# First expert tile's rows loaded from their fixed place after the first padding, padding by SP and ACT, expert words read late

## The chip, the cores and the metric

One core of a Trainium2 chip runs the kernel. The metric is the device time of one execution in microseconds, lower is better. Engines are TensorE (PE, with its weight loads as PEld), VectorE (DVE), ScalarE (ACT), GpSimd (POOL) and SyncE (SP, which only issues DMAs here). A "q" behind an engine's name in a row stands for its instruction queue: register loads and operations, branches, waits and the issue of DMAs.

## The reference

Two blocks run one after the other on x of 2 x 1024 rows with 256 columns. The first is a gated cross attention over 77 keys with 16 heads, its result added to x. The second normalizes each of the 2048 rows, chooses one of 8 experts for it, and adds that expert's two layers (256 to 1024, Gelu, 1024 to 256):

```python
scores = jnp.einsum('bsh,he->bse', x, wr) + br
expert_id = jnp.argmax(scores, axis=-1)
h = jax.nn.gelu(jnp.einsum('bsh,ehf->ebsf', x, w1) + b1[:, None, None, :], approximate=False)
y = jnp.einsum('ebsf,efh->ebsh', h, w2) + b2[:, None, None, :]
out = jnp.einsum('ebsh,bse->bsh', y, one_hot)
x = x + jnp.tanh(g_ffn[0]) * out
```

## The kernel before, in words

The first half (to about 194 us) goes through 16 tiles of 128 rows: attention, the sum with x, the router's scores, the choice of an expert, and the rank of each row among the rows of its expert. POOL scatters each finished row (256 values, scale, shift, its number) to its place in `rowbuf` in DRAM, where each expert has a region of CAP = 2176 rows. Expert 0's region begins at row 0.

The rows of one expert need not fill whole tiles. So behind the last row of each expert 128 rows of padding are written (`pad_rows`, with a row number out of bounds). Where they go is in `ptab`, one word for each expert, written by VectorE once TensorE has summed all counts (line 912, `n_ok`, then line 1234). One more padding goes to a fixed place behind all regions (line 468). Of the other eight SP issues those of experts 0 to 2 and ACT those of experts 3 and 4, in hardware loops (lines 471 to 473 and 700 to 702), and POOL issues the last three as indirect DMAs with a table of lane addresses `ppos` (line 1235, lines 585 to 588).

VectorE then works out two tables, each step waiting for the one before: `rtab`, where each of the 23 tiles of the second half begins in `rowbuf` (`rows_ok`, line 1253), and `qtab`, three words in which the experts of all tiles are packed, eight to a word (`tabs_ok`, line 1258). `experts(eng)` loads all three words into registers of an engine.

SP waits for all scatters (`row_free`) and all paddings (`padded`, `pool_padded`), then loads the rows of tiles 0 to 2 (`load_rows`, lines 481 to 485). TensorE fills the time with 80 products that nobody reads (`keep_warm(WARM[7])`, line 913).

The second half is one software pipeline of 23 tiles, step s doing different parts of different tiles on every engine, in an order written out by hand. Tile t is normalized on VectorE (`normal`, line 1267), transposed on TensorE (`turned`, line 924), split into a high part by ACT (line 717) and a low part by VectorE (line 1287), multiplied in step t+2 (line 956), put through Gelu by ACT (line 727), split again by VectorE (line 1306) and POOL (line 595), and multiplied again in step t+4 (line 971). Between, ACT and VectorE split the weights that were not ready in the first half into high and low pieces (lines 397 and 404, pieces 8 to 15, one in each of steps 1 to 9), and SP requests the next piece once one is done (`load_piece`). SP issues the rows of tile s+3 in step s.

In steps 0 and 1 TensorE has only transposes (tiles 0 and 1), and from step 2 on it transposes tile s behind the products of chunks 6 and 7 of step s (line 975).

## Time and profile before

| | before |
|---|---|
| median of 3 runs | 350.96 us (350.77 to 351.61) |
| the profiled execution | 351.02 us, span 349.3 us |
| TensorE busy | 323.5 us, 93% |
| VectorE busy | 259.8 us, 74% |
| ScalarE busy | 217.9 us, 62% |
| GpSimd busy | 158.6 us, 45% |
| mean granted TensorE clock | 0.991 of full speed |

The span runs from the first to the last instruction, and the execution's time is 1.7 us longer. A busy share is an average over stages: the change touches a stretch of some 12 us between the halves (194 to 207 us) and the steps behind it, so the timeline and the chain of that stretch are read, not the averages. Ends of matmuls are modelled; starts are recorded.

### The profile page before, as it was taken

Reading aid. Unit: us, or ns where it says so; the run is one execution under the profiler, and the core shown is the slowest. Engines: PE = TensorE matmul, PEld = TensorE weight load, DVE = VectorE, ACT = ScalarE, POOL = GpSimd, SP = SyncE. Lnnn points to the kernel's source line nnn. Section 1 sums busy time; section 2 is a strip of 40 time slices with the busy share of each in tenths; the row PEclk is TensorE's granted clock in tenths of the full one; section 3 lists DMA queues with packets and bytes.
Section 4 is the critical chain, followed back from the end, with each engine's and each line's share of the span. In section 5 each row is a group of like instructions: output and inputs, shape, how many; then the busy total and the mean of one; then the engine's idle time right before and its main releaser. Section 6 shows DMA issues by size and latency. Waiting matters only on the chain.

```text
span 349.3 us, 9397 instructions
## 1 busy us (share of the span) xinstructions
PE 323.5 (93%) x2953; PEld 259.8 (74%) x2953; DVE 259.8 (74%) x726; ACT 217.9 (62%) x851; POOL 158.6 (45%) x142
## 2 busy tenths in 40 slices
PE   3999998889999999999999869999999999999990
PEld 3898765667778888887887757777778888888850
DVE  2699753798989999989986637899985756657451
ACT  1368478998979999999940128678644444444420
POOL 8153021333545444444443502457864646556451
PEclk9999999999999999999999989999999999999998
DMA  5950150313323341414154425656434343423200
GB/s 193 361 201 1 32 211 0 102 64 124 83 102 85 98 160 39 151 33 152 32 182 161 145 68 176 218 194 200 134 107 138 136 168 110 158 107 136 82 10 0
DMA packets 26387, 42.40 MB, mean 121 GB/s; under 512 B 2985, under 2 KB 20613, under 8 KB 26213
## 3 DMA queue, kind: packets, MB, share of 16 engines
q1 hardware_dynamic: 20805, 34.69, 29.4%
q0 software_dynamic: 2016, 4.63, 3.8%
q10 hardware_dynamic: 3520, 2.49, 2.5%
q8 instruction: 26, 0.43, 0.5%
q14 instruction: 20, 0.16, 0.2%
HBM read 29.56 MB, written 6.34 MB: 103 GB/s over the span
## 4 chain that ended last, share of the span: by engine, by line
PE 73%; ACT 9%; DVE 8%; issue 3%; POOL 2%; SPq 1%; DMA 1%; ACTq 0%; DVEq 0%; POOLq 0%
PE ps L956 19%; PE ps L971 17%; PE ps L827 11%; PE ps L858 9%; ACT WALL L675 6%; PE ps L818 4%; PE ps L797 2%; PE ps L760 2%; PE ps L809 2%; PE ps L924 2%; ACT WALL L397 2%; PE ps L780 1%; ACT pth L659 1%; DVE WALL L1017 1%; PE ps L839 1%
## 5 line engine op out<-in xcount | busy, mean ns | idle before, releaser
L675 ACT ACTIVATE WALL<-ps,nb 128x77 f32<-128x77 f32 x256 | 79.1, 363 | 13.6 <-DVE nb L1155 13.6
L727 ACT ACTIVATE hid<-ps,b1c 128x128 f32<-128x128 f32 x184 | 52.7, 369 | 54.8 <-PE ps L956 54.5
L956 PE MATMUL ps<-fxh,WALL 128*128 128x128 f16 x528 | 82.0, 223 | 0.4 <-issue 0.2
L595 POOL TENSOR_TENSOR hl<-hid,hh 128x1024 f16<-128x1024 f32 x22 | 46.7, 2125 | 58.7 <-DVE hh L1306 58.7
L971 PE MATMUL ps<-WALL,hh 128*128 x184 | 69.1, 380 | 0.8 <-DVE yo L1280 0.8
L574 POOL TENSOR_TENSOR WALL<-WALL,rz 128x1232 f32<-128x1232 f32 x16 | 36.0, 2249 | 68.3 <-DVE rz L1186 68.3
L675 ACT ACTIVATION_READ_ACCUMULATOR WALL<-ps,nb 128x1 f32 x256 | 62.4, 244 | 0.0
L956 PEld LDWEIGHTS ps<-fxh,WALL 128*128 x528 | 49.5, 99 | 10.5 <-issue 3.3
L971 PE MATMUL ps<-WALL,hl 128*128 x184 | 49.9, 273 | 0.0
L858 PE MATMUL ps<-WALL,xth 128*128 128x462 f16 (+1 forms) x192 | 48.5, 336 | 0.4 <-ACT WALL L675 0.4
L827 PE MATMUL ps<-vwh,pth 128*128 128x256 f16 x160 | 43.6, 273 | 0.1
L827 PE MATMUL ps<-vwh,ptl 128*128 128x256 f16 x160 | 43.6, 273 | 0.0
L827 PE MATMUL ps<-vwl,pth 128*128 128x256 f16 x160 | 43.6, 273 | 0.0
L404 DVE SCALAR_TENSOR_TENSOR WALL<-stage,WALL 128x1024 f16<-128x1024 f32 (+1 forms) x22 | 42.9, 1951 | 0.0
L956 PE MATMUL ps<-fxh,w1c 128*128 128x128 f16 x208 | 40.2, 219 | 0.0
L956 PE MATMUL ps<-fxl,w1c 128*128 128x128 f16 x208 | 40.2, 219 | 0.0
L1306 DVE CAST hh<-hid 128x1024 f16<-128x1024 f32 x22 | 15.2, 689 | 28.2 <-ACT hid L727 28.2
L602 POOL DMA_INDIRECT out_dram<-yo,ids x23 | 30.3, 1318 | 8.5 <-issue 5.4
L397 ACT ACTIVATE WALL<-stage 128x2048 f16<-128x2048 f32 (+1 forms) x20 | 32.8, 1641 | 1.8 <-DMA stage<-in_L_ffn_w_dram 1.8
L956 PE MATMUL ps<-fxl,WALL 128*128 128x128 f16 x160 | 32.7, 224 | 0.0
L858 PE MATMUL ps<-WALL,xtl 128*128 128x462 f16 (+1 forms) x96 | 32.3, 336 | 0.0
L1148 DVE TENSOR_REDUCE mx<-ps 128x6 f32<-128x462 f32 (+1 forms) x48 | 27.8, 580 | 1.4 <-PE ps L858 1.4
(149 smaller groups left out, 687.4 us busy)
## 6 DMA issues: line engine op xcount, KB each, us to landing
stage<-in_L_ffn_w_dram SPq DMA_DIRECT2D x16, 1024.0 KB, 5.5
w1c<-WALL SPq DMA_DIRECT2D x13, 512.0 KB, 3.0
rr<-rowbuf SPq DMA_DIRECT2D x23, 130.0 KB, 2.2
WALL<-in_x_dram SPq DMA_DIRECT2D x4, 512.0 KB, 10.9
xr<-in_x_dram ACTq DMA_DIRECT2D x16, 128.0 KB, 2.0
WALL<-in_L_xattn_Wq_dram SPq DMA_DIRECT2D x1, 1024.0 KB, 9.9
WALL<-in_L_xattn_Wv_dram SPq DMA_DIRECT2D x1, 1024.0 KB, 10.9
WALL<-in_L_xattn_Wo_dram SPq DMA_DIRECT2D x1, 1024.0 KB, 12.2
```

Source lines behind the costliest of these rows:

```text
L397: nc.scalar.activation(hi, src, ACT.Copy, scale=(SC_W1, SC_W2)[p % 2]).then_inc(w_hi, 2 // parts)
L404: ins = nc.vector.scalar_tensor_tensor(lo, src, (SC_W1, SC_W2)[p % 2], hi, ALU.mult, ALU.subtract)
L574: pool.tensor_tensor(pv, pv, rz[:, par, :].unsqueeze(2).to_broadcast([P, H, KEYS]), ALU.mult).then_inc(s_nm, 1)
L595: pool.tensor_tensor(hl[:, par, :, :], hid[:, par, :, :], hh[:, par, :, :], ALU.subtract).then_inc(f_hl, 1)
L602: pool.indirect_dma_start(outf[:, :], bass.IndirectOffsetOnAxis(ids[:, t, :], 0), yo[:, t % OUTS, :], None, bounds_check=NTOK - 1, oob_is_ ...
L675: ins = act.activation(probs[:, par, h * KEYS:(h + 1) * KEYS], S[g][:, (h - h0) * KEYS:(h - h0 + 1) * KEYS], ACT.Exp, bias=nb[:, h:h + 1], ...
L727: ins = act.activation(hid[:, par, cc, :], ps[2 + 2 * par + g][:, c * P:(c + 1) * P], ACT.Gelu, bias=b1c[:, bass.ds(e * FC + cc, 1)], scal ...
L827: ins = pe.matmul(bank[:, 0:D], l[:, t % 2, c, :], r[:, t % 2, c, :], start=(c == 0 and i == 0), stop=(c == KC - 1 and i == 2))
L858: ins = pe.matmul(S[g][:, 0:nh * KEYS], l[:, k, xs], r[:, par, k, cols], start=(k == 0 and i == 0), stop=(k == DK - 1 and i == 2))
L956: ins = pe.matmul(dst, w, r[:, par, k, :], start=(k == 0 and i == 0), stop=(k == DK - 1 and i == 2))
L971: ins = pe.matmul(dst, l, part_of(e_out, at, n), start=(c == 0 and i == 0), stop=(c == FC - 1 and i == 1))
L1148: dve.tensor_reduce(mx[:, h0:h0 + nh], S[g][:, 0:nh * KEYS].rearrange("p (h k) -> p h k", k=KEYS), X_AXIS, ALU.max).then_inc(s_mx, 1)
```

## The change

- POOL's three paddings go, and with them `ppos` and `pool_padded`. SP issues those of experts 0 to 2, now written out without a loop and each with a semaphore of its own; ACT issues those of experts 3 to 7 in its loop, which is moved behind its Gelu table load.
- The padding at the fixed place is moved on SP ahead of the weight loads.
- SP loads tile 0 from row 0 of `rowbuf`, without a table word, once all scatters and the first padding have landed. Tiles 1 and 2 wait for their own padding at most (a tile t begins in the region of expert t or an earlier one), and tile 3 for all paddings.
- ACT, TensorE and VectorE load the first word of `qtab` before the pipeline, and the others when they are needed. SP still loads all three at once.
- `keep_warm` runs 34 products, then 4 and 4 around TensorE's second word load, in place of 80.
- Tile 1 is normalized on VectorE in step 1, behind tile 0's low part, in place of step 0, and transposed on TensorE behind chunks 2 and 3 of step 2, in place of step 1.

```diff
--- before.py
+++ after.py
@@ -159,7 +159,6 @@
         vj = sb("vj", [P, NT], F32)
         rtab = sb("rtab", [P, NT], I32)
         ptab = sb("ptab", [P, NE], I32)
-        ppos = sb("ppos", [P, NE], I32)
         gelu_at = sb("gelu_at", [P, 1], F32)
         lane = sb("lane", [P, 1], F32)
 
@@ -205,7 +204,7 @@
         ps = [ctx.enter_context(nc.psum_tensor(f"ps{i}", [P, 512], F32)) for i in range(8)]
         S = ps[0:NB]
         O2 = ps[0]
-        WARM = (10, 7, 4, 4, 10, 4, 10, 80)
+        WARM = (10, 7, 4, 4, 10, 4, 10, 34, 4)
         PT = ps[3:6]
         O = ps[6]
         R = ps[7]
@@ -277,8 +276,8 @@
         w_hi = sem("w_hi")
         w_lo = sem("w_lo")
         pad0 = sem("pad0")
+        pad_of = [sem("pad_of0"), sem("pad_of1"), sem("pad_of2")]
         padded = sem("padded")
-        pool_padded = sem("pool_padded")
         ld_b2 = sem("ld_b2")
         tab = sem("tab")
         tabs_ok = sem("tabs_ok")
@@ -342,11 +341,18 @@
             for s in range(NT + FLAG):
                 body(s, s % 2)
 
-        PAD_SPLIT = (3, 5)
+        PAD_FIRST = 3
         FIRST = 4
 
         def fhas(s, lag):
             return 0 <= s - lag < NT
+
+        def packs_of(eng):
+            regs = {}
+
+            def load_pack(q):
+                regs[q] = eng.value_load(qtab[0:1, q:q + 1], min_val=0, max_val=NE ** DIGITS - 1)
+            return load_pack, lambda t: regs[t // DIGITS] // NE ** (t % DIGITS) % NE
 
         def experts(eng):
             regs = [eng.value_load(qtab[0:1, q:q + 1], min_val=0, max_val=NE ** DIGITS - 1) for q in range(QP)]
@@ -456,6 +462,8 @@
                                  xv[:, i * T // 4:(i + 1) * T // 4, b, :]).then_inc(ld_x[i], 16)
             sp.dma_start(wv_s, wv.rearrange("(k p) n -> p k n", p=P)).then_inc(ld_wv, 16)
             sp.dma_start(wo_s, wo.rearrange("(a p) d -> p a d", p=P)).then_inc(ld_wo, 16)
+            sp.wait_ge(pad0, 1)
+            sp.dma_start(rowbuf[NE * CAP:NE * CAP + P, :], pad_rows[:, :]).then_inc(padded, 16)
             sp.wait_ge(filled, len(fills))
             for p in range(EARLY + 2):
                 load_piece(p)
@@ -464,24 +472,25 @@
             sp.dma_start(b2t[:, :, :].rearrange("p e d -> p (e d)"),
                          b2.rearrange("e d -> (e d)").unsqueeze(0).to_broadcast([P, NE * D])).then_inc(ld_b2, 16)
 
-            sp.wait_ge(pad0, 1)
-            sp.dma_start(rowbuf[NE * CAP:NE * CAP + P, :], pad_rows[:, :]).then_inc(padded, 16)
-
             sp.wait_ge(pads_ok, 1)
-            with sp.Fori(0, PAD_SPLIT[0]) as e:
-                r = sp.value_load(ptab[0:1, bass.ds(e, 1)], min_val=0, max_val=NE * CAP)
-                sp.dma_start(rowbuf[bass.ds(r, P), :], pad_rows[:, :]).then_inc(padded, 16)
-            sp.wait_ge(rows_ok, 1)
+            for e in range(PAD_FIRST):
+                r = sp.value_load(ptab[0:1, e:e + 1], min_val=0, max_val=NE * CAP)
+                sp.dma_start(rowbuf[bass.ds(r, P), :], pad_rows[:, :]).then_inc(pad_of[e], 16)
 
             for i in range(ROWS):
                 sp.wait_ge(row_free[i], 16 * (T // ROWS))
-            sp.wait_ge(padded, 16 * (PAD_SPLIT[1] + 1))
-            sp.wait_ge(pool_padded, 16 * (NE - PAD_SPLIT[1]))
+            sp.wait_ge(pad_of[0], 16)
+            sp.dma_start(rr[:, 0, :], rowbuf[0:P, :]).then_inc(ld_r[0], 16)
+            sp.wait_ge(rows_ok, 1)
 
             def load_rows(t):
                 r = sp.value_load(rtab[0:1, t:t + 1], min_val=0, max_val=NE * CAP)
+                if t < PAD_FIRST:
+                    sp.wait_ge(pad_of[t], 16)
+                elif t == PAD_FIRST:
+                    sp.wait_ge(padded, 16 * (NE - PAD_FIRST + 1))
                 sp.dma_start(rr[:, t % RING, :], rowbuf[bass.ds(r, P), :]).then_inc(ld_r[t % SEMS], 16)
-            for t in range(AHEAD):
+            for t in range(1, AHEAD):
                 load_rows(t)
             sp.wait_ge(tabs_ok, 1)
             expert = experts(sp)
@@ -582,10 +591,6 @@
             deviation(T - 1)
             for tile in range(T - 3, T):
                 scatter(tile)
-            pool.wait_ge(pads_ok, 2)
-            for e in range(PAD_SPLIT[1], NE):
-                pool.indirect_dma_start(rowbuf[:, :], bass.IndirectOffsetOnAxis(ppos[:, e:e + 1], 0),
-                                        pad_rows[:, :], None).then_inc(pool_padded, 16)
 
             def fbody(s, par):
                 if 0 <= s - 2 < NT - 1:
@@ -695,19 +700,19 @@
             for tile in range(T - 3, T):
                 turned_rows(tile)
 
+            act.wait_ge(s_sc, NB * T)
+            act.wait_ge(s_pt, NB * T)
+
+            act.activation(gelu_at[:, :], nhalf[:, 0:1], ACT.Gelu)
             act.wait_ge(pad0, 1)
             act.wait_ge(pads_ok, 1)
-            with act.Fori(*PAD_SPLIT) as e:
+            with act.Fori(PAD_FIRST, NE) as e:
                 r = act.value_load(ptab[0:1, bass.ds(e, 1)], min_val=0, max_val=NE * CAP)
                 act.dma_start(rowbuf[bass.ds(r, P), :], pad_rows[:, :]).then_inc(padded, 16)
-
-            act.wait_ge(s_sc, NB * T)
-            act.wait_ge(s_pt, NB * T)
-
-            act.activation(gelu_at[:, :], nhalf[:, 0:1], ACT.Gelu)
             act.wait_ge(tabs_ok, 1)
 
-            expert = experts(act)
+            load_pack, expert = packs_of(act)
+            load_pack(0)
 
             def fbody(s, par):
                 if fhas(s, 1):
@@ -716,6 +721,8 @@
                     wait(act, f_h, 2 * (t - 1))
                     act.activation(fxh[:, 1 - par, :, :].rearrange("p k m -> p (k m)"), ps[1 - par][:, 0:D],
                                    ACT.Copy).then_inc(f_xh, 1)
+                if 0 < s and s % DIGITS == 0 and s // DIGITS < QP:
+                    load_pack(s // DIGITS)
                 if fhas(s, 2):
                     t = s - 2
                     e = expert(t)
@@ -912,7 +919,11 @@
             pe.matmul(RP, ones[:, :], seen[:, :], start=True, stop=True).then_inc(n_ok, 1)
             keep_warm(WARM[7])
             pe.wait_ge(tabs_ok, 1)
-            expert = experts(pe)
+            load_pack, expert = packs_of(pe)
+            load_pack(0)
+            keep_warm(WARM[8])
+            load_pack(1)
+            keep_warm(WARM[8])
 
             def part_of(e, at, n):
                 return wflat[:, at:at + (NE - 1) * EXP + n][:, bass.ds(e * EXP, n)]
@@ -926,9 +937,10 @@
                     ins.then_inc(f_xt, 1)
 
             def fbody(s, par):
-                if fhas(s, 0) and not fhas(s, 2):
+                if s == 0:
                     for k in range(DK):
-                        turned(s, k)
+                        turned(0, k)
+                    load_pack(2)
                 if fhas(s, 4):
                     e_out = expert(s - 4)
                     if s < FPEEL:
@@ -972,6 +984,8 @@
                                             stop=(c == FC - 1 and i == 1))
                         if c == FC - 1:
                             ins.then_inc(f_y, 1)
+                    if s == 2 and c in (2, 3):
+                        turned(1, c - 2)
                     if fhas(s, 0) and fhas(s, 2) and c in (6, 7):
                         turned(s, c - 6)
                 if s == FPEEL - 1:
@@ -1232,7 +1246,6 @@
             dve.wait_ge(n_ok, 1)
             v = lambda t, a, b: t[:, 0:a * b].rearrange("p (a b) -> p a b", a=a)
             dve.tensor_copy(ptab[:, :], RP).then_inc(pads_ok, 1)
-            dve.tensor_scalar(ppos[:, :], RP, lane[:, 0:1], None, ALU.add).then_inc(pads_ok, 1)
             link(dve.tensor_tensor(v(tA, NE, T), RP.unsqueeze(2).to_broadcast([P, NE, T]), k128[:, :, :],
                                    ALU.is_gt))
             link(dve.tensor_reduce(nt_e[:, :], v(tA, NE, T), X_AXIS, ALU.add))
@@ -1258,7 +1271,8 @@
             dve.tensor_copy(qtab[:, :], qsum[:, :]).then_inc(tabs_ok, 1)
             dve.tensor_scalar(gate_s[:, :], gates[:, 3:4], 1.0 / SC_W2, None, ALU.mult)
             dve.wait_ge(tabs_ok, 1)
-            expert = experts(dve)
+            load_pack, expert = packs_of(dve)
+            load_pack(0)
 
             def normal(t):
                 r = rr[:, t % RING, :]
@@ -1281,12 +1295,16 @@
                                              rr[:, t % RING, 0:D], ALU.mult, ALU.add).then_inc(f_yo, 1)
                 if s == 0:
                     normal(0)
+                if 0 < s and s % DIGITS == 0 and s // DIGITS < QP:
+                    load_pack(s // DIGITS)
                 if fhas(s, 1):
                     t, r = s - 1, rr[:, (s - 1) % RING, :]
                     dve.wait_ge(f_xh, t + 1)
                     dve.tensor_tensor(fxl[:, 1 - par, :, :].rearrange("p k m -> p (k m)"), ps[1 - par][:, 0:D],
                                       fxh[:, 1 - par, :, :].rearrange("p k m -> p (k m)"),
                                       ALU.subtract).then_inc(f_xl, 1)
+                if s == 1:
+                    normal(1)
                 if s - 1 in AT_FSTEP:
                     low_of_piece(AT_FSTEP[s - 1])
                 if fhas(s, 1):
@@ -1297,7 +1315,7 @@
                                              b2t[:, :, :].rearrange("p e d -> p (e d)")[:, bass.ds(expert(t) * D, D)],
                                              gates[:, 3:4], r[:, 0:D], ALU.mult, ALU.add).then_inc(f_pre, 1)
                     dve.tensor_copy(ids[:, t, :], r[:, D + 2:D + 3]).then_inc(f_id, 1)
-                if s + 1 < NT:
+                if 1 <= s < NT - 1:
                     normal(s + 1)
                 if 0 <= s - 2 < NT - 1:
                     t = s - 2
```

## Rows read from the trace of the kernel before

**Rows 1.** The page, busy time, share of the span and instructions of each engine

```profile
PE 323.5 (93%) x2953; PEld 259.8 (74%) x2953; DVE 259.8 (74%) x726; ACT 217.9 (62%) x851; POOL 158.6 (45%) x142
```

**Rows 2.** Waits of TensorE, VectorE, ScalarE, 207 to 349 us: total, times, longest

```profile
PE ps L971 <- DVE yo L1280: 0.8, 1, 0.8
...
DVE hh L1306 <- ACT hid L727: 28.2, 15, 2.4
...
ACT hid L727 <- PE ps L956: 54.5, 38, 1.9
```

**Rows 3.** Timeline of TensorE, 194 to 207.5 us: start, duration, what, idle before

```profile
194.43 8.89 PE L844 MATMUL ps<-ones 128*128 128x256 bf16 x80
205.46 0.44 PE L924 MATMUL ps<-ident,xnf 128*128 128x128 f32 x2 [2.14 <-DVE xnf L1267]
206.45 0.69 PE L924 MATMUL ps<-ident,xnf 128*128 128x128 f32 x2 [0.56 <-DVE xnf L1267]
207.03 0.28 PE L956 MATMUL ps<-fxh,WALL 128*128 128x128 f16 x1
```

**Rows 4.** The chain of waits, 194 to 206 us: start, duration, what

```profile
194.96 0.48 SPq L472
...
199.64 2.28 DMA rowbuf<-pad_rows
...
202.81 0.36 SPq L483
...
203.95 2.01 DMA rr<-rowbuf
```

**Rows 5.** Timeline of ScalarE, 190 to 206 us

```profile
195.92 2.41 ACTq L702 DMA_DIRECT2D rowbuf<-pad_rows  x2
198.55 1.28 ACT L707 ACT_TABLE_LOAD   x1 [7.29 <-issue]
...
205.93 0.38 ACT L717 ACTIVATE fxh<-ps 128x256 f16<-128x256 f32 x1 [5.88 <-PE ps L924]
```

**Rows 6.** Landings: first padding, last scatter, a weight piece, all row loads (L483)

```profile
rowbuf<-pad_rows SPq DMA_DIRECT2D x1, 130.0 KB, 3.3
rowbuf<-row,pos POOLq DMA_INDIRECT x1, 2.8
...
stage<-in_L_ffn_w_dram SPq DMA_DIRECT2D x1, 1024.0 KB, 5.5
...
DMA to landing us min/median/max: 2.0/2.2/5.5
```

**Rows 7.** Word loads and ScalarE's issues by line: count, ns min/median/max, first and last start

```profile
L701 ACTq TENSOR_LOAD <-ptab x2: 469/658/846, 195.0 to 196.7; - x2
L702 ACTq DMA_DIRECT2D rowbuf<-pad_rows x2: 359/387/415, 195.9 to 198.0; - x2
L352 ACTq TENSOR_LOAD <-qtab x3: 403/545/645, 198.7 to 200.3; - x3
L482 SPq TENSOR_LOAD <-rtab x23: 262/268/281, 202.1 to 304.9; - x23
```

**Rows 8.** Timeline of VectorE and GpSimd, 204 to 214 us

```profile
204.99 0.41 DVE L1267 TENSOR_SCALAR xnf<-rr 128x256 f32<-128x256 f32 x1 [6.27 <-DMA rr<-rowbuf]
208.76 2.28 DVE L404 SCALAR_TENSOR_TENSOR WALL<-stage,WALL 128x2048 f16<-128x2048 f32 x1
213.61 2.12 POOL L595 TENSOR_TENSOR hl<-hid,hh 128x1024 f16<-128x1024 f32 x1 [13.78 <-DVE hh L1306]
```

**Rows 9.** The chain of waits, 210 to 218 us

```profile
210.90 0.20 PE ps L924
...
217.15 0.39 PE ps L971 x2
```

**Rows 10.** Work by stretch: length, engines' busy time and instructions, granted clock, DMA share

```profile
206.30:206.40 0.10, 0.00 (x0) 0.00 (x0) 0.10 (x2) 0.10 (x2) 0.00 (x0) 0.78 0.53 187
209.70:209.80 0.10, 0.10 (x4) 0.10 (x3) 0.10 (x1) 0.00 (x0) 0.00 (x0) 0.66 0.68 239
```

More of the change, by code:

```diff
@@ L696, in _ @@
                 turned_rows(tile)
-            act.wait_ge(pad0, 1)
-            act.wait_ge(pads_ok, 1)
-            with act.Fori(*PAD_SPLIT) as e:
-                r = act.value_load(ptab[0:1, bass.ds(e, 1)], min_val=0, max_val=NE * CAP)
-                act.dma_start(rowbuf[bass.ds(r, P), :], pad_rows[:, :]).then_inc(padded, 16)
             act.wait_ge(s_sc, NB * T)
@@ L707, in _ @@
             act.activation(gelu_at[:, :], nhalf[:, 0:1], ACT.Gelu)
+            act.wait_ge(pad0, 1)
+            act.wait_ge(pads_ok, 1)
+            with act.Fori(PAD_FIRST, NE) as e:
+                r = act.value_load(ptab[0:1, bass.ds(e, 1)], min_val=0, max_val=NE * CAP)
+                act.dma_start(rowbuf[bass.ds(r, P), :], pad_rows[:, :]).then_inc(padded, 16)
             act.wait_ge(tabs_ok, 1)
-            expert = experts(act)
+            load_pack, expert = packs_of(act)
+            load_pack(0)
             def fbody(s, par):
```

## The prediction, made before the changed kernel was run

> **What bounds the kernel now.** I read the page first. TensorE is busy for 93% of the span [rows 1], so the question is where the other 7% lies, and whether the change touches it. The second view is the table of waits of TensorE after 207 us: over the whole second half the only wait of note is one of 0.8 us [rows 2]. So whatever moves the first expert matmul (line 956) earlier moves the end by nearly as much, unless a new wait opens behind it. The third view is the timeline of TensorE over the seam between the two halves [rows 3]: 80 keep-warm products run to 203.3, tile 0 is transposed at 205.46, tile 1 at 206.45, and the first real product starts at 207.03. The chain [rows 4] says why so late: the sum of counts is there by 194.9, SP then loads the first padding address (194.96) and issues three paddings one by one, the last of them lands at 201.9, and only then are the rows of tiles 0 and 1 requested; tile 1's land at 205.96. ScalarE [rows 5] issues two paddings, loads the Gelu table, and converts tile 0 at 205.93, 1.10 us ahead of the first product.
>
> **Part 1: tile 0's rows early.** SP's paddings no longer run in a loop, and the load of tile 0 (fixed address, no table word) waits for the first padding only, and for all scatters. The first padding was issued at 195.94 and landed in at most 3.3 us [rows 6], so by 199.2. The last scatter started at 195.08 and took about 2.8 [rows 6], so by 198. Behind the third padding: a static issue of SP costs 0.77 us beside its word load (two row loads: one issued at 202.81, the next one's transfer recorded from 203.95, so issued near 203.85, with a word load of 0.27 between [rows 4, 7]). With word loads of 0.66, the median of ScalarE's loads of the same table [rows 7], the second and third paddings start at 197.4 and 198.8, the third ends at 199.15, and tile 0's load goes out at about 199.3. With the 2.2 us of a row load [rows 6] it lands at 201.5 where it landed at 204.99. VectorE's 0.41 [rows 8] and TensorE's 0.44 [rows 3] make it transposed at 202.4. SP's next two loads (1.05 us apart) follow at 200.4 and 201.5. If this were the only limit, ScalarE would convert tile 0 at 202.4, and the first product would start 1.10 later, at 203.5: 3.5 us earlier than now.
>
> **Part 2: five paddings on ScalarE's queue.** POOL's three indirect paddings go, SP keeps three, and ScalarE gets five in place of two, all of them ahead of its conversion of tile 0. What is queued behind them is line 717, and TensorE's first product waits for that, so this is the path. Two issues took 2.41 us from the start of the first to the end of the second, an issue being 0.39 [rows 5, 7]: the pitch is 2.02, of which 0.85 was the second word load, so 1.2 us are loop and issue. The word load is what I must size for the later three. On ScalarE it took 0.47 and 0.85 (the paddings) and 0.40 to 0.65 (the expert words); on SP in the quieter time after 202 it took 0.26 to 0.28 [rows 7]. The quick end is 0.27 each, the slow end 0.85 each. I take 0.6, 0.45 and 0.35, since DVE, PE and SP load words as well until about 203, and fewer toward the end. Issues then start at 195.9, 197.95, 199.75, 201.4 and 202.95; the last ends at 203.35. The gap from the second issue's end (198.33) to the next instruction was 0.2 [rows 5], and the one expert word now needed costs 0.35 and some 0.25 of register work: line 717 can start at 204.15 instead of 205.93. Adding 1.10, the first product starts at 205.25, a gain of **1.8 us**. Slow loads (0.85 each, and for the expert word) put line 717 at 206.0, a gain of nothing; quick ones (0.27) at 203.3, a gain of 2.6. Tile 0 is ready 1.7 us before ScalarE is, so what SP costs is hidden.
> The Trainium skill (DMA: Bandwidth & Descriptors, Latency and other measured facts) gives a floor of about 600 ns for such a load. The trace agrees for ScalarE (medians 0.55 and 0.66) and not for SP, whose 23 loads took 0.26 to 0.28 [rows 7]. By that floor the three later loads and the expert word would cost 0.65 us more than I take, an estimate from that page, and the time would be 350.4.
>
> **Part 3: what leaves at no price.** The Gelu table load (1.28) and its activation move ahead of the paddings, into the idle time of ScalarE after 191.3; they were under the wait for rows before, and would cost 1.5 on the path if they had stayed behind five paddings. The table of lane addresses (0.22 of VectorE) goes. One of three words is loaded first on VectorE, TensorE and ScalarE; on VectorE and TensorE that was hidden and stays hidden (ready at 199.5 against rows at 201.5), on ScalarE it saves two loads of about 0.8 with their register work, which the sum above already has. Later words (steps 8 and 16) cost 0.3 to 0.85 on engines that wait for others in most steps, ScalarE 1.4 us on average in 38 waits, VectorE 1.9 in 15 [rows 2]: nothing. Were that cover gone they would cost up to 0.85 each. Keep-warm falls from 80 to 34 + 4 + 4: 38 products fewer, 4.2 us at the pitch of 0.11 [rows 3], so TensorE's warm stretch ends near 200.8 and not 203.3, ahead of the first product by 4.45 us (now 3.7).
>
> **Part 4: tile 1's transposes inside tile 0's products.** They used to run while TensorE waited for tile 0's low part. Now they stand between products. At full clock the first of a pair costs 0.20 in the chain [rows 9], so a pair 0.3 to 0.4; at half clock up to twice that. I take **0.45 us lost**. With it tile 1's conversion on ScalarE can't start before chunk 3 is done, about A+3.2 (A is the first product), so VectorE's weight piece behind tile 1's low part (now at 208.76, A+1.7, lasting 2.28 [rows 8]) starts at about A+3.9. VectorE then still has some 1.0 us of small work and the cast of tile 0's hidden values, and ends at A+7.9; POOL's 2.12 us [rows 8], which now start at A+6.6, end at about A+10.0. TensorE wants it at 217.15, which is A+10.1 [rows 9], now A+10.5 with the transposes. That is covered with 0.4 us to spare. The next weight piece is requested 2 us later, and a piece takes 5.5 us to land [rows 6], so a stall may come two steps on. I put 0.1 us on all of this, between 0 and 1.
>
> **The clock.** It fell at 206.35 and rose at 209.75 [rows 10], between its two levels of 2.4 and 1.2 GHz: 2.7 us of products ran at half speed, which cost 1.35 us. Before it fell TensorE had been nearly idle since 203.3. After the change the idle time begins earlier and is 0.7 us longer, so a fall is likely as well; how much of the work then runs slowly can't be read from one case. Bounds: no fall gives 1.35 back; a slow stretch that begins at A = 205.25 and still ends at 209.75 holds 4.5 us of work, costs 2.25, and so takes 0.9 more. I take no difference.
>
> **The sum**, against the profiled execution (351.02, span 349.3, so 1.7 outside the span; the median of the runs is 350.96, so both can be used): 1.8 - 0.45 - 0.1 = 1.25 us less, **349.8 us**. The tile load of tile 3, which waits for all paddings (the fifth issued at 202.95 lands at 205.7), comes at 208.2 and is wanted near 212: hidden.
>
> **Rivals.**
> *ScalarE's queue is quicker than I take.* With 0.27 per word the first product is at 204.4: 2.6 - 0.55 = 2.05 us less, 348.9; with the clock not falling, 347.6. For it: SP's 23 loads. Against it: no load of ScalarE was under 0.40.
> *The gain is given back at the seam.* The longer slow stretch costs 0.9 (350.7), or word loads at 0.6 cost 0.65 (350.4). For it: TensorE is idle longer just before. The Trainium skill (TensorE: Matmul & The Clock Gate, What's actually happening) says that throttled is the default and activity releases it; the trace agrees, 0.50 until 209.7 and 1.00 after. By that rule alone the earlier end of keep-warm speaks against the change, for the same 0.9.
> *Slower.* The five paddings cost ScalarE what they saved: if each word takes 0.85 (the one contended load seen), line 717 starts at 206.0, no earlier than now. The transposes (0.45) then stand alone, and the later conversion of tile 1 makes POOL's result late at step 4 and the weight piece late two steps on, up to 1 us. It decides from word loads of about 0.75 on average, and gives 351.5 to 352.5. Against it: the later loads run when two other engines have finished theirs.
> *The change doesn't do what it says:* a first padding or scatter that lands more than 1.7 us late would put tile 0 behind ScalarE again. The latest landing of a padding was 3.3, which is already in the sum; I give it no chance of its own beyond a share of the second rival.
>
> **How the numbers follow.** My forecast, 349.8 (own range 349.2 to 350.3), 0.46; quicker queue or clock 0.18; given back at the seam 0.24; slower 0.12. About 0.3% (1.05 us, so 349.9 and 352.0) is what can be told from no change. Faster: 0.18 and two thirds of 0.46, 0.49; slower by that much: a little over half of the slower case and a tail, 0.10; within: the rest, 0.41. The range leaves out the quick end with no fall of the clock and the worst of the slower case: 348.5 to 351.5.
>
> **What would show it.** Tile 0's rows landing near 201.5 (part 1). Five issues on ScalarE's queue from 195.9 to 203.3, line 717 within 0.5 us of 204.15 and after TensorE's transposes by over 1 us (part 2). First product near 205.25. TensorE's transposes of tile 1 between products, and no wait of its own at step 4 (part 4). Granted clock 0.50 for some 2.7 us of work. Wrong: line 717 directly behind tile 0's transposes (the rows then bound), a new wait of TensorE on POOL's or VectorE's results, or a slow clock from the first product on for 4 us.

## The result, and the profile of the changed kernel

The changed kernel takes 348.69 us, median of 5 runs (347.66 to 349.21), against 350.96 (350.77 to 351.61). The ratio is 0.9924, with a 95% interval of 0.9907 to 0.9941: faster by 0.6 to 0.9%. The forecast was 349.8. Its sign held, and the outer range (348.5 to 351.5) holds the time, but the forecast's own range (349.2 to 350.3) does not: the gain is nearly twice what the sum gave. The profiled execution took 348.69, with a span of 347.0 where it was 349.3.

TensorE's timeline over the seam, which answers to [rows 3] (columns as there):

```profile
194.20 3.87 PE L851 MATMUL ps<-ones 128*128 128x256 bf16 x34
199.43 1.28 PE L851 MATMUL ps<-ones 128*128 128x256 bf16 x8 [1.35 <-issue]
201.58 0.44 PE L935 MATMUL ps<-ident,xnf 128*128 128x128 f32 x2 [0.87 <-DVE xnf L1281]
204.81 0.29 PE L968 MATMUL ps<-fxh,WALL 128*128 128x128 f16 x1 [2.79 <-DVE fxl L1303]
```

Tile 0 is transposed at 201.58, and TensorE then stands still for 2.8 us until the first product at 204.81 (207.03 before). ScalarE's timeline and SP's, which answer to [rows 5]:

```profile
195.70 7.26 ACTq L711 DMA_DIRECT2D rowbuf<-pad_rows  x5
203.71 0.38 ACT L722 ACTIVATE fxh<-ps 128x256 f16<-128x256 f32 x1 [11.16 <-issue]
```

```profile
195.55 2.79 SPq L478 DMA_DIRECT2D rowbuf<-pad_rows  x3
198.53 0.34 SPq L483 DMA_DIRECT2D rr<-rowbuf  x1
199.88 7.31 SPq L492 DMA_DIRECT2D rr<-rowbuf  x5
```

The five issues end at 202.96 and the conversion follows at 203.71. Its transposes had been ready since 202.02, so ScalarE's queue was late by 1.7 us, as the prediction had it. SP sent for tile 0's rows at 198.53 (forecast 199.3).

The chain of waits from there on, which answers to [rows 9], with products of steps 2 and 3 in it (a piece of the chain runs to the end of its last product, about 0.2 us behind that product's start):

```profile
204.81 2.10 PE ps L968 x18
206.91 0.21 PE ps L935
...
210.28 2.94 PE ps L968 x42
213.22 0.20 PE ps L935
```

And work by stretch, which answers to [rows 10] (the third number from the end is the granted clock):

```profile
205.00:209.00 4.00, 4.00 (x38) 3.85 (x37) 1.23 (x5) 1.88 (x5) 0.00 (x0) 0.50 0.36 100
209.50:213.00 3.50, 3.50 (x54) 3.12 (x51) 2.93 (x5) 2.70 (x5) 0.48 (x1) 1.00 0.15 19
```

The clock was down to 1.2 GHz from about 202.6 to 209.4, so 4.6 us of products ran at half clock, where it had been 2.7 us. That is one of the signs of being wrong that the prediction named ("a slow clock from the first product on for 4 us"). All the same the second half did not get longer. To read this and all the experiments, three moments of each profile are enough: **T**, when VectorE writes the table of padding addresses (line 1248 of the changed kernel, 1234 of the one before); **A**, the first product of the second half; **B**, the first product of step 4's second matmul (line 983). Before, B is at 217.04, in the changed kernel at 214.79; what lies behind B is the span less that.

| | T | T to A | A to B | B to the end | median us |
|---|---|---|---|---|---|
| before | 194.61 | 12.42 | 10.01 | 132.26 | 350.96 |
| changed | 194.38 | 10.43 | 9.98 | 132.21 | 348.69 |
| e1 POOL pads three again | 194.28 | 9.26 | 10.42 | 132.24 | 347.90 |
| e2 SP pads two, late | 194.79 | 8.46 | 9.92 | 132.53 | 347.16 |
| e3 tile 1's transposes ahead again | 194.71 | 10.31 | 9.92 | 131.96 | 348.63 |
| e4 20 more keep-warm products | 194.44 | 10.18 | 9.97 | 132.01 | 348.35 |
| e5 e4, fixed addresses for tiles 0 and 1 | 195.10 | 10.45 | 8.56 | 132.59 | 348.13 |
| e6 tile 0's rows late again | 194.99 | 15.26 | 10.28 | 131.97 | 354.05 |
| e7 ScalarE loads three words ahead | 194.38 | 11.18 | 9.94 | 132.00 | 349.98 |
| e8 ScalarE's paddings written out | 195.19 | 8.65 | 9.94 | 131.92 | 347.33 |
| e9 table load behind the paddings | 194.82 | 10.92 | 9.98 | 131.98 | 349.39 |
| e10 paddings dealt out anew | 194.55 | 8.96 | 9.96 | 133.53 | 347.76 |
| e11 e10, tile 1 ahead, tile 0 fixed, warm | 194.85 | 9.76 | 8.10 | 132.19 | 346.06 |
| e12 e8, tile 0 fixed, warm | 194.75 | 8.70 | 8.55 | 132.00 | 345.61 |

The kernel before, measured beside them, gave medians of 350.95 (e1 to e4), 351.35 (e5 to e8), 351.25 (e9 to e11) and 351.28 (e12). T closes work that no experiment's edit touches (the change itself moves only the issue of one padding ahead of it), and it moves by 0.9 us from profile to profile. So I count 0.23 of the 2.3 us between the two spans as no gain of the change; 1.99 came between T and A, 0.03 between A and B and 0.05 behind B. B to the end lies within 131.9 and 132.3 in eleven of the fourteen profiles; the other three (e2, e5, e10) are taken up below.

### The profile page after: what moved, and what is told of

Same layout as the page of the kernel before. It is cut to its first block, busy times and chain, and to the rows that moved or that the text cites. A ratio compares the mean times of both kernels' runs of the same rounds, so it can differ in the third digit from the quotient of the medians.

```text
span 347.0 us, 9327 instructions
## 1 busy us (share of the span) xinstructions
PE 320.5 (92%) x2915; PEld 257.2 (74%) x2915; DVE 259.5 (75%) x725; ACT 217.2 (63%) x851; POOL 155.7 (45%) x139
## 4 chain that ended last, share of the span: by engine, by line
PE 69%; ACT 9%; DVE 9%; DMA 3%; issue 3%; ACTq 2%; POOL 2%; SPq 1%; DVEq 0%; POOLq 0%
PE ps L968 19%; PE ps L983 17%; PE ps L834 11%; PE ps L865 10%; ACT WALL L680 6%; PE ps L825 4%; DMA WALL<-in_x_dram 3%; PE ps L804 2%; PE ps L816 2%; DVE bst L1057 2%; ACT WALL L403 2%; PE ps L935 1%; ACTq L710 1%; ACT pth L664 1%; DVE WALL L1031 1%
```

## The experiments

**Is ScalarE's queue the last limit ahead of A?** e1 gives POOL its three paddings back (with their table of lane addresses), e2 moves two of ScalarE's five to SP, behind the loads of tiles 1 and 2.

```diff
 e1
-with act.Fori(PAD_FIRST, NE) as e:
+with act.Fori(PAD_FIRST, 5) as e:
+pool.wait_ge(pads_ok, 2)
+for e in range(5, NE):
+    pool.indirect_dma_start(rowbuf[:, :], bass.IndirectOffsetOnAxis(ppos[:, e:e + 1], 0), pad_rows[:, :], None)
 e2
-with act.Fori(PAD_FIRST, NE) as e:
+with act.Fori(PAD_FIRST, 6) as e:
 for t in range(1, AHEAD):
     load_rows(t)
+for e in range(6, NE):
+    r = sp.value_load(ptab[0:1, e:e + 1], ...)
+    sp.dma_start(rowbuf[bass.ds(r, P), :], pad_rows[:, :]).then_inc(padded, 16)
```

> The changed kernel, with one part undone: POOL issues the last three paddings again, ScalarE two. Theory Q (ScalarE's padding queue is the last limit ahead of the first product, the rows of tile 0 are ready 1.7 us earlier): ScalarE is free at about 199, its conversion of tile 0 follows TensorE's transposes at 202.05 and not 203.71, the first product starts near 203.15 and not 204.81; the time falls by 1.65 us to about 347.0. Rival R (rows or clock are the limit, the queue only looks like it): the first product stays near 204.8 or what is gained there is lost behind it, time 348.7.

> The changed kernel, with two of ScalarE's five paddings moved to SP behind its loads of tiles 1 and 2. Theory Q: ScalarE is free 3.2 us earlier, at 200.5; limit is then tile 0's transposes at 202.05, first product near 203.15, time about 347.0; the load of tile 3 waits for SP's last padding (lands near 206.5) and is hidden. Rival W (the late paddings hold up tile 3 and the weight pieces behind it on SP): the gain is lost in steps 4 to 6, time 348 to 349.

Measured: 347.90 (ratio to before 0.991, 0.9891 to 0.9929) and 347.16 (0.9887, 0.9868 to 0.9906); 347.0 was expected of both. ScalarE's timeline of e1 and then of e2:

```profile
195.61 2.40 ACTq L719 DMA_DIRECT2D rowbuf<-pad_rows  x2
202.44 0.38 ACT L730 ACTIVATE fxh<-ps 128x256 f16<-128x256 f32 x1 [9.99 <-PE ps L943]
```

```profile
196.11 4.02 ACTq L715 DMA_DIRECT2D rowbuf<-pad_rows  x3
202.15 0.38 ACT L726 ACTIVATE fxh<-ps 128x256 f16<-128x256 f32 x1 [9.19 <-PE ps L939]
```

The conversion now waits for TensorE's transposes ("<-PE") and not for its own queue. T to A falls by 1.2 and 2.0. Theory Q is confirmed. e1 got less for two reasons: its first loaded row tile took 3.0 us to land and not 2.2 as in e2, and A to B grew to 10.42, which is taken up with e5. In e2 a part of rival W shows as well. ScalarE waited 2.6 us for a weight piece and TensorE then 0.5, and B to the end is 132.53:

```profile
216.22 1.91 ACT L404 ACTIVATE WALL<-stage 128x2048 f16<-128x2048 f32 x1 [2.60 <-DMA stage<-in_L_ffn_w_dram]
219.06 0.23 PE L972 MATMUL ps<-fxh,WALL 128*128 128x128 f16 x1 [0.48 <-issue]
```

The three runs with two paddings behind the rows on SP (e2, e10, e11) are the only experiments in which TensorE has such a wait in the steps right behind B, of 0.5, 1.25 and 0.17 us. Whether the paddings are the cause is not shown: e2's piece was requested at 209.78, no later than e8's (209.94), and landed later.

**How much hangs on the early load?** e6 undoes it: tile 0's rows wait for all paddings and their table word.

```diff
-sp.wait_ge(pad_of[0], 16)
-sp.dma_start(rr[:, 0, :], rowbuf[0:P, :]).then_inc(ld_r[0], 16)
+for e in range(PAD_FIRST):
+    sp.wait_ge(pad_of[e], 16)
+sp.wait_ge(padded, 16 * (NE - PAD_FIRST + 1))
-for t in range(1, AHEAD):
+for t in range(AHEAD):
     load_rows(t)
```

> The changed kernel, with its first part undone: tile 0's rows are loaded by their table word once all paddings have landed, ScalarE still issues five. ScalarE's fifth padding goes out at 202.6 and lands near 205.1, tile 0's rows are requested at 205.9 and land at 208.0, first product at 210.0 and not 204.8. Both theories of the seam give 353.9, slower than before; the point is how much of the change hangs on the early load. If it is under 351, paddings land earlier than their issue times say.

Measured: 354.05, ratio 1.007 (1.0052 to 1.0088), T to A 15.26. The change without the early load is a loss of 0.7% against before; the early load is worth 4.8 us between T and A beside it.

**What makes ScalarE's queue slow?** Three things stand in it: the loop, the expert word, and (in e9, where before had it) the table load. e8 writes the paddings out, e7 loads all three words ahead, e9 moves the Gelu activation behind the loop.

```diff
 e8
-with act.Fori(PAD_FIRST, NE) as e:
-    r = act.value_load(ptab[0:1, bass.ds(e, 1)], ...)
+for e in range(PAD_FIRST, NE):
+    r = act.value_load(ptab[0:1, e:e + 1], ...)
 e7
-load_pack(0)
+for q in range(QP):
+    load_pack(q)
 e9
-act.activation(gelu_at[:, :], nhalf[:, 0:1], ACT.Gelu)
 ...
+act.activation(gelu_at[:, :], nhalf[:, 0:1], ACT.Gelu)
 act.wait_ge(tabs_ok, 1)
```

> The changed kernel, with ScalarE's five paddings written out and not in a loop. Theory Q with the loop as its larger part: SP's paddings without a loop follow each other at 1.22 us, ScalarE's with one at 1.73; without it ScalarE is free 1.5 to 2 us earlier, the conversion of tile 0 follows its transposes at 202.1, first product 203.2 to 203.5, time 347.2. Rival (the word loads set the pitch): conversion within 0.3 of 203.7, time 348.6.

> The changed kernel, with all three expert words loaded by ScalarE ahead of tile 0's conversion. Theory Q: one word costs 0.57 us of ScalarE's queue (203.14 to 203.71), two more move the conversion to 204.85 and the time to 349.8. Rival: the words are hidden under a wait, 348.7.

> The changed kernel, with the Gelu table load behind ScalarE's five paddings, where the order of before had it. Prediction, part 3: 1.5 us on the path, conversion of tile 0 at 205.2 after the writing of the table of addresses at 194.4, first product 11.9 behind that instead of 10.4, time 350.2. Rival (the load of the expert word runs in the queue while the table loads, as the queue read words during the table load before): 0.9 us, time 349.6.

Measured: e8 347.33 (0.9885, 0.987 to 0.9899), e7 349.98 (0.9958, 0.9945 to 0.9971), e9 349.39 (0.995, 0.9937 to 0.9963). The padding words' loads by line (count, ns min/median/max), first ScalarE's and SP's of the changed kernel, then ScalarE's of e8, and e8's five issues:

```profile
L710 ACTq TENSOR_LOAD <-ptab x5: 477/520/906, 194.8 to 201.7; - x5
L477 SPq TENSOR_LOAD <-ptab x3: 278/471/471, 194.6 to 197.1; - x3
```

```profile
L710 ACTq TENSOR_LOAD <-ptab x5: 282/287/483, 195.4 to 200.2; - x5
...
196.36 4.84 ACTq L711 DMA_DIRECT2D rowbuf<-pad_rows  x5
```

Written out, the pitch of the paddings is 1.12 us ((4.84 - 0.35) / 4), in the loop 1.73 ((7.26 - 0.34) / 4). About half of the 0.6 us is the word load itself: the four loads within that stretch took 0.62 us on average in the loop and 0.33 written out. The other half comes with the loop's own instructions. The prediction put the dear loads down to other engines loading at the same time. e8 speaks against that: in the same stretch and beside the same loads of the others its median was 0.29, and its second load and SP's second, which both began at 196.8, took 0.29 and 0.28. What makes one load dear stays open. It is not just that the loop's counter picks the element: two of SP's three loads, written out, took 0.47, e8's own first and third 0.47 and 0.48, and a load in the loop took 0.28 in e7 and 0.29 in e9. The Trainium skill (DMA: Bandwidth & Descriptors, Latency and other measured facts) has a floor of about 600 ns for such a load, and says that it is amortized by unrolling; the runs agree on unrolling, and both e8's median of 0.29 and the loop's of 0.52 are under the floor.

e7's two further words took 1.1 us of ScalarE's queue (203.38 to its conversion at 204.46); between T and A 0.75 of it shows, since this run's paddings went out 0.30 quicker. e9's rows read the same way:

```profile
196.15 6.94 ACTq L710 DMA_DIRECT2D rowbuf<-pad_rows  x5
203.26 1.28 ACT L711 ACT_TABLE_LOAD   x1 [11.78 <-issue]
204.55 0.20 ACT L711 ACTIVATE gelu_at<-nhalf 128x1 f32<-128x1 f32 x1
204.66 0.37 ACT L722 ACTIVATE fxh<-ps 128x256 f16<-128x256 f32 x1
```

From the end of the fifth issue to the conversion it is 1.57 us (203.09 to 204.66), where the changed kernel has 0.75. So the table load cost 0.8 there and not the 1.5 of part 3; the rival had 0.9. Between T and A 0.49 shows, as here too the paddings went out 0.32 quicker (6.94 and not 7.26). ScalarE converts tile 0 right behind the table: the queue had read the expert word while the table was loading, so only one of the two counts.

**Do the transposes between products cost anything, and does the half clock?** e3 puts tile 1's normalization and transposes back ahead of tile 0's products; e4 keeps TensorE busy up to A.

```diff
 e3 (TensorE; on VectorE normal(1) goes back into step 0)
-if s == 0:
+if s in (0, 1):
     for k in range(DK):
-        turned(0, k)
+        turned(s, k)
 ...
-if s == 2 and c in (2, 3):
-    turned(1, c - 2)
 e4
 load_pack(2)
+keep_warm(20)
```

> The changed kernel, with tile 1 normalized in step 0 and transposed in step 1 again, ahead of tile 0's products, as before. Theory T of the prediction (two transposes between products cost 0.45 us): first product unchanged at 204.8, the stretch from it to the first product of step 4 is 0.3 to 0.45 shorter than 9.40, time 348.3. Rival S (steps 2 and 3 are limited by how fast TensorE's queue issues, not by the array, so that transposes between products cost nothing): stretch 9.4 to 9.5, time 348.7.

> The changed kernel, with 20 more keep-warm products behind tile 0's transposes, so that TensorE works up to 204.5, just ahead of the first product. Theory C (the half clock costs half of the work that runs in it, as the prediction had it: 4.4 us of work in the profile of the changed kernel, so 2.2): granted clock 1.0 throughout or a shorter fall, time 346.5. Rival S (TensorE's queue is the limit in steps 2 and 3, about 0.09 us for each product at either clock): clock 1.0, each product of step 2 takes 0.08 to 0.09 instead of 0.107, step 3 loses what step 2 gains, and the time is 348.4 to 348.7.

Measured: 348.63 and 348.35, A to B 9.92 and 9.97 against 9.98. In e3 A stayed where it was, counted from T, within 0.12. So the transposes cost 0.06 us at most and not 0.45. Where they stand they do take about what the prediction put, 0.21 us each at half clock (the L935 row at 206.91 above); the products behind them then followed each other more quickly, and nothing was left of it. In e4 the clock never fell:

```profile
204.62 1.62 PE ps L969 x18
...
209.30 3.79 PE ps L969 x42
```

```profile
205.00:209.00 4.00, 4.00 (x49) 3.33 (x47) 2.12 (x5) 2.09 (x6) 0.00 (x0) 1.00 0.38 100
```

Counted from start to start, step 2's first 18 products took 1.46 us in e4 (204.62 to 206.08), 0.081 each, against 1.89 (204.81 to 206.70), 0.105 each, in the changed kernel. Step 3 was slower by about the same: 42 products in 3.79, 0.090 each, against 2.94, 0.070. Step 2 lasts 4.68 and step 3 4.78 in e4, 5.31 and 4.09 in the changed kernel, the sum 9.46 and 9.40. This is what theory S says: something other than the array paces these two steps, and while the array is slow that something works ahead.

A second limit lies close by, POOL's result for tile 0, for which step 4's second matmul waits. First the changed kernel, then e4:

```profile
212.52 2.13 POOL L600 TENSOR_TENSOR hl<-hid,hh 128x1024 f16<-128x1024 f32 x1 [16.71 <-DVE hh L1324]
...
211.40 2.12 POOL L600 TENSOR_TENSOR hl<-hid,hh 128x1024 f16<-128x1024 f32 x1 [15.53 <-DVE hh L1325]
```

In the changed kernel POOL ends at 214.65 and B follows 0.14 later, about the distance that it has in e5 and e12 (0.16 and 0.15), where TensorE is seen waiting for POOL. So B hung on POOL there, by less than 0.1 us, which is about the 0.06 that e3 gave back. In e4 POOL is done 1.07 us ahead of B, so that its 9.97 is TensorE's own.

**Is it the queue's register work?** In both steps each product's weights are addressed through a register (the expert is known only at run time). By line, in the changed kernel from 203 to 214 us:

```profile
L968 PEldq FUSED_REGOPS  x64: 46/46/57, 204.7 to 213.6; - x64
L968 PEld LDWEIGHTS ps<-fxh,WALL x64: 95/98/151, 204.8 to 213.7; 128*128 x64
L968 PEld LDWEIGHTS ps<-fxl,WALL x32: 97/99/151, 204.8 to 213.5; 128*128 x32
```

There are 64 register operations (`FUSED_REGOPS`) for 96 weight loads. e5 is e4 with expert 0 written in for tiles 0 and 1.

```diff
-e_in = expert(s - 2)
+e_in = expert(s - 2) if s > 3 else 0
 def part_of(e, at, n):
+    if isinstance(e, int):
+        return wflat[:, e * EXP + at:e * EXP + at + n]
```

> The kernel with 20 more keep-warm products, and the weights of tiles 0 and 1 addressed without registers (expert 0 written into the program; the expert of these two tiles is not looked up). Theory S (in steps 2 and 3 TensorE's queue is the limit, since it works out an address in registers for every weight load): products at 0.056 to 0.065 us and not 0.09 in both steps; the first product of step 4's second matmul, 9.97 us behind the first product of all, comes at 8.5, limited then by POOL's result for tile 0; time 1.4 less, 346.9. Rival (the 0.09 is the array's or the weight load's own pace): distance 9.9 to 10.0, time 348.4.

Measured: 348.13 (0.9901, 0.9884 to 0.9917), A to B 8.56. The chain of e5 and its clock:

```profile
205.72 1.00 PE ps L971 x18
...
208.08 2.28 DVE WALL L410
...
211.83 2.13 POOL hl L600
...
214.11 0.64 PE ps L986 x2
214.75 0.64 PE ps L971 x6
```

```profile
212.00:213.90 1.90, 0.68 (x6) 0.42 (x6) 1.78 (x2) 1.90 (x9) 1.90 (x1) 1.00 0.93 362
214.00:216.00 2.00, 1.89 (x12) 1.36 (x13) 2.00 (x1) 0.81 (x2) 0.00 (x0) 0.58 0.52 198
```

The products ran at 0.056 us each (18 in 1.00), and A to B fell by 1.4, so theory S is shown: the register work sets the 0.08 to 0.09. But B was then set by VectorE's weight piece and POOL, as expected. TensorE was busy for 0.68 of 1.90 us while it waited, the clock fell, and six groups of products in step 4 took 0.60 to 0.64 each and not 0.33, 1.9 us in all. Part of that was made up in the steps behind; from B to the end e5 lasts 132.59 and e4 132.01, so 0.6 of the 1.4 won is gone. The medians are only 0.2 apart (348.13 and 348.35), where 346.9 was expected. The half clock is free in steps 2 and 3 up to a point, and costs in step 4. e1 shows where the free part ends: its A came early, the clock stayed at half past 209, 5.5 us of work at least, and A to B grew by 0.44. In e6, the only other run with over 5 us of slow products (5.4), it grew by 0.30; in e2 and e8, with 3.4 each, it did not grow. The row is e1's:

```profile
203.50:209.00 5.50, 5.46 (x49) 5.27 (x50) 2.72 (x6) 2.55 (x6) 0.00 (x0) 0.50 0.28 74
```

**Versions that should beat both.** e10 deals the paddings out by what each queue has to do next (SP 0, 1, rows 0 to 2, then 6, 7; ScalarE 2 to 5 written out). e11 adds tile 1 ahead, fixed addresses for tile 0 alone, and 12 more keep-warm products. e12 is the changed kernel with only three small edits.

```diff
 e12
-WARM = (10, 7, 4, 4, 10, 4, 10, 34, 4)
+WARM = (10, 7, 4, 4, 10, 4, 10, 42, 4)
-with act.Fori(PAD_FIRST, NE) as e:
-    r = act.value_load(ptab[0:1, bass.ds(e, 1)], ...)
+for e in range(PAD_FIRST, NE):
+    r = act.value_load(ptab[0:1, e:e + 1], ...)
-e_in = expert(s - 2)
+e_in = expert(s - 2) if s > 2 else 0
     turned(0, k)
+    keep_warm(6)
```

> The changed kernel with the paddings dealt out by what each queue has to do next: SP 0 and 1, then tile 0's rows, those of tiles 1 and 2, then paddings 6 and 7; ScalarE 2 to 5, written out. Theory Q with the rows as the next limit (first product 8.5 to 8.65 us behind the table of addresses in the two runs that freed ScalarE): tile 0's rows go out 0.45 earlier, first product 8.0 to 8.2 behind it instead of 10.43, time 346.6. Rival: with six or more DMAs in flight the padding or the rows land later, first product at 8.5, time 347.2.

> The last one, and also: tile 1 normalized and transposed ahead of tile 0's products, tile 0's weights addressed without registers (expert 0, whose first rows tile 0 already is), and keep-warm up to the first product. Theory S: step 2 runs at 0.056 us a product and step 3 at 0.09; POOL's result for tile 0 comes 7.9 behind the first product, so that neither waits for the other and the clock doesn't fall; distance from the first product to the first one of step 4's second matmul 8.0 and not 9.97, time 344.8. Rival (it ends as in the run with both tiles' addresses fixed, where TensorE waited for POOL, the clock fell and the gain was lost): distance 8.5 to 9, slow products in step 4, time 346.3.

> The changed kernel with three small edits: ScalarE's five paddings written out, tile 0's weights addressed without registers, and keep-warm stretched by 14 products. Unlike the run before it, tile 1 stays behind tile 0's low part and SP's order is the changed kernel's. Theory: first product 8.6 us behind the table of addresses (as in the run with the paddings written out), first product of step 4's second matmul 8.6 behind that, limited by VectorE's weight piece and POOL's result for tile 0; sum 17.2 and not 20.41, time 345.6, half a microsecond under the run before. Rival (waiting for POOL lets the clock fall again, as with both tiles' addresses fixed): half clock at the start of step 4, time 346.5 to 347.

Measured: e10 347.76 (0.9898, 0.9883 to 0.9913), e11 346.06 (0.9851, 0.9837 to 0.9865), e12 345.61 (0.9842, 0.9827 to 0.9858).

e10 was a miss. Its profile has 1.5 us more behind B than the others, since ScalarE waited 3.2 us for a weight piece and TensorE then 1.25, but its median is no better than e8's either. Tile 0's rows went out at 198.63, 4.1 behind T as in the changed kernel: SP was earlier, but then waited for the first padding, which took 2.8 us to land. That, and T to A of 8.96, are nearer to the rival than to theory Q. e11 missed its 344.8 as well: it reached the A to B that was expected (8.10, expected 8.0), and lost between T and A, since VectorE now normalizes tile 1 ahead of tile 0's low part and waits for its rows. It also made tile 3's rows late behind SP's two paddings and three words (VectorE, and the chain):

```profile
203.72 0.41 DVE L1288 TENSOR_SCALAR xnf<-rr 128x256 f32<-128x256 f32 x1 [1.57 <-DMA rr<-rowbuf]
```

```profile
207.07 2.16 DMA rr<-rowbuf
209.33 0.41 DVE xnf L1288
```

e12 keeps the changed kernel's order and came out at 345.6 as expected, with the clock at 1.00 from 200 to 222. Its chain now runs through the rows and POOL, not through ScalarE's queue:

```profile
195.92 3.00 DMA rowbuf<-pad_rows
...
199.01 2.49 DMA rr<-rowbuf
...
203.45 1.16 PE ps L971 x18
...
209.73 2.13 POOL hl L600
...
212.00 0.50 PE ps L986 x2
```

Its fixed address for tile 0 rests on expert 0 having a row, as the change's fixed place of tile 0 does; e5's rests on more (both tiles belong to expert 0), which holds for these inputs.

## Why the prediction came out as it did

- **What bounds.** Held. TensorE waits for little behind A, and what moved A moved the end: 1.99 us between T and A, and 132.2 to 132.3 us behind B in both.
- **Part 1, the early rows.** Held in its mechanism. Rows were asked for at 198.53 (forecast 199.3), and transposed at 202.02 (202.4): SP's padding loads took 0.28 and 0.47 where 0.66 was put, and the rows took 2.6 us to land and not 2.2. e6 shows its worth.
- **Part 2, five paddings on ScalarE.** Held: line 717's conversion came 9.33 behind T where the forecast had 9.54 (204.15 - 194.61), and 1.7 us behind the transposes (forecast 1.7). The three later word loads were taken as 0.6, 0.45 and 0.35 and took 0.52, 0.51 and 0.55. Loop and issue beside a load took 1.1 and not 1.2, so the sum came out near with errors both ways. The reason given for the sizes (other engines' loads, fewer toward the end) was wrong (e8), and what does make a load dear stays open. Two bounds don't come out of their own terms: four loads of 0.85 give 205.8 and not 206.0, four of 0.27 give 203.5 and not 203.3. The floor of 0.6 was said to agree with ScalarE by the medians, though loads of 0.40 and 0.47 [rows 7] were already under it.
- **Part 3.** The table load was off the path as said, but its price if left there was 0.8, not 1.5 (e9). The later words cost nothing that shows.
- **Part 4, the transposes: the step that failed.** "I take 0.45 us lost", with 0.1 for what follows, was the term that was mis-sized. A to B measured 9.98 against 10.01, a loss of nothing, and e3 gives 0.06. I had priced an instruction by its duration at the array and carried that to the end, through a stretch that the queue's register work paces. The chain of the kernel before had the row that says so, in step 3 at full clock, 0.091 us for a product:

```profile
211.75 3.82 PE ps L956 x42
```

What part 4 said of POOL was near: its result came at A+9.84 (forecast A+10.0), but with nothing to spare and not 0.4.

- **The clock.** "I take no difference" was right in the end by luck, and wrong in its working. The clock did what the lower bound described, 4.6 us of slow products, and it did not cost the 2.3 us that halving gives, because steps 2 and 3 are paced by register work (e4, e5). The prediction also said that the 2.7 us of before had cost 1.35; A to B was 10.01 with them and is 9.97 in e4 with none, so they cost about nothing.
- **The sum.** 1.25 was forecast, 2.3 is between the spans. Of the 1.05 between them 0.58 is part 4, 0.21 is ScalarE's queue counted from T, 0.23 is T itself, which I count as no effect of the change, and the last 0.03 is 0.05 behind B less 0.02 of rounding.
- **Rivals.** By its time the result is nearest to the quicker queue (348.9), but not by its cause: the later three loads took 0.51 to 0.55 and not 0.27. The gain was not given back at the seam, since neither the clock nor the transposes cost what that rival needed. Slower did not happen; e6 shows that half of the change alone would have been slower, by another mechanism than the one I named.

## What to carry to other kernels

Ask what paces each stretch before pricing an edit in it: where TensorE's queue works out addresses for the weight loads, extra transposes and even half the clock can be free, and where it does not, they cost. A DMA issue with a word load is a cost of the queue that issues it, so give it to a queue whose next work is due late, and write short loops out. When one limit is lifted, look which engine comes next; here VectorE and POOL did, and TensorE's wait for them let the clock fall.

## What the runs showed of the hardware that I had not expected

- ScalarE's padding word load took 0.29 us written out and 0.52 in the loop (medians of e8 and of the changed kernel), and the padding's pitch was 1.12 against 1.73. Single loads of both forms took 0.28 and 0.47.
- Products of 128 columns with register addresses went at 0.081 to 0.090 us each at 2.4 GHz in steps 2 and 3 (e4), with fixed ones at 0.056 (e5). In step 4, between the second matmuls, they took 0.33 for six, 0.056 each, with register addresses too. While the array was at 1.2 GHz the queue got ahead, and the 42 products of step 3 went at 0.070. The Trainium skill (TensorE: Matmul & The Clock Gate, Architectural detail: the array is 16x 32x32, not 1x 128x128) gives TensorE a queue of 64 entries, which fits a lead of this kind; no run here measured its depth.
- ScalarE's queue read a word from memory while the engine loaded a table, so the two overlapped (e9).
- Padding writes of 130 KB landed in 1.7 to 3.6 us and tile 0's row load, where it goes early, in 2.2 to 3.0. The 0.8 between e1 and e2 in that load is all of their difference between T and A.
